# One exponential for two, LayerNorm columns in PSUM, rows turned a step earlier and two-part routing weights in a cross-attention and mixture-of-experts kernel

### What is the reference?

```python
x = x + xattn(layernorm(x), ctx, wq, wk, wv, wproj)
x = x + ffn(layernorm(x), gate_w, gate_bias, experts, shared)

def xattn(x, y, wq, wk, wv, wproj):            # 16 heads of 8, causal mask
    q, k, v = x @ wq.T, y @ wk.T, y @ wv.T     # reshaped (b, 16, s, 8)
    scores = einsum('bhqd,bhkd->bhqk', q, k) / sqrt(8)
    attn = softmax(where(mask, -inf, scores))
    return einsum('bhqk,bhkd->bhqd', attn, v).reshape(b, s, 128) @ wproj.T

def ffn(x):                                    # 32 experts of width 64, shared one of 128
    scores = sigmoid(x @ gate_w.T)
    choice = scores + gate_bias                # 4 groups of 8
    group_scores = top_k(choice.reshape(T, 4, 8), 2).sum(-1)
    masked = where(in_top_2_groups, choice, 0)
    idx = top_k(masked, 8)
    w = scores[idx] / (scores[idx].sum(-1) + 1e-20) * 2.5
    outs = (silu(x @ gate[e].T) * (x @ up[e].T)) @ down[e].T
    return sum_over_idx(w * outs) + shared_mlp(x)
```

### What was edited?

- ScalarE makes one exponential a step (float32); GpSimd copies it to float16 (`Ph`) and then subtracts.
- The second LayerNorm keeps its variance and scratch columns in PSUM (`small`), the Newton step is reordered, and VectorE ends with `offset` = -mean/sigma; ScalarE normalises the rows.
- Beside each piece of `divide` only one operation of `post` is issued on VectorE, and six (four at first) beside each piece of `shift`.
- Half 0's rows are turned at step 13 instead of 14, with three dummy matmuls ahead, and the logits go to PSUM bank 3, a bank of scores, at step 14, with the sigmoid behind them there; the table loaded ahead is the sigmoid's instead of Silu's.
- Routing weights are two float16 parts, scaled by RSCALE = 16384, which `wroute` takes back out; the dummy matmuls ahead of the turned weights are two instead of five.

```diff
 XSCALE = 4096.0
+RSCALE = 16384.0
 WSCALE = 16384.0
...
         ch = sb("ch", [P, P], F16)
-        sel = sb("sel", [3 * NE, PAIRS, P], BF16)
+        sel = sb("sel", [2 * NE, PAIRS, P], F16)
         identf = cf[:, 0:P]
...
         wsum = sb("wsum", [P, RL])
-        w3 = sb("w3", [P, RL, 3, NE], BF16)
-
-        W3T = Sm.rearrange("p b g i j -> p (b g i j)")[0:3 * NE, 0:TOK].bitcast(BF16)\
+        w2 = sb("w2", [P, RL, 2, NE], F16)
+
+        W2T = Sm.rearrange("p b g i j -> p (b g i j)")[0:2 * NE, 0:TOK].bitcast(F16)\
             .rearrange("p (f n) -> p f n", f=HALVES)
...
         LOW_ACT = 3
-        WAIT_FOR_W3 = 5
+        WAIT_FOR_ROWS = 3
+        WAIT_FOR_W2 = 2
         WPEAKS = 6
...
-        POST = {0: dict(proj=11, turn=14, logits=14.75, scored=15),
-                1: dict(proj=2, turn=7, logits=9, scored=9, w3=15)}
-
-        PER_OP_FIRST, PER_OP, PER_OP_END, PER_OP1 = 2, 5, 2, 3
+        POST = {0: dict(proj=11, normalise=13, turn=13, logits=14, scored=14),
+                1: dict(proj=2, normalise=6, turn=7, logits=9, scored=9, w2=15)}
+
+        PER_OP_FIRST, PER_OP, PER_OP1 = 4, 6, 3
...
                     pool.wait_ge(pT_psum, t - BUF + 1)
+                nc.gpsimd.tensor_copy(Ph[:, t % BUF], P32[:, t % BUF]).then_inc(rounded, 1)
+                pool.wait_ge(rounded, t + 1)
                 nc.gpsimd.tensor_tensor(Pl[:, t % BUF], P32[:, t % BUF], Ph[:, t % BUF], ALU.subtract)\
...
                 b = t % BUF
-                nc.scalar.activation(Ph[:, b], Sm[:, b], ACT.Exp, bias=bias12[:, 0:1], scale=escale[:, 0:1])
                 nc.scalar.activation(P32[:, b], Sm[:, b], ACT.Exp, bias=bias12[:, 0:1], scale=escale[:, 0:1])\
...
                 step = POST[hf]
+                if at == step["normalise"]:
+                    act.wait_ge(root_ready, hf + 1)
+                    for r in range(RL):
+                        i = nc.scalar.activation(xn2[:, hf, r], x1[:, hf, r], ACT.Identity, bias=offset[:, r:r + 1],
+                                                 scale=lny[:, r:r + 1])
+                    i.then_inc(xn2_ready, 1)
                 if at == step["turn"]:
...
                     if hf:
-                        act.wait_ge(w3_ready, hf)
-
-                    logits = ps[:, MISC, 0:RL * NE].rearrange("p (r e) -> p r e", e=NE)
+                        act.wait_ge(w2_ready, hf)
+
+                    logits = ps[:, MISC if hf else 3, 0:RL * NE].rearrange("p (r e) -> p r e", e=NE)
                     nc.scalar.activation(gs[:, :, :], logits, ACT.Sigmoid).then_inc(gscore_ready, 1)
-                if at == step.get("w3", NT):
-                    act.wait_ge(w3T_psum, hf + 1)
-                    nc.scalar.copy(W3T[:, hf], ps[0:3 * NE, MISC, 0:TOK // 2].bitcast(BF16)).then_inc(w3T_ready, 1)
+                if at == step.get("w2", NT):
+                    act.wait_ge(w2T_psum, hf + 1)
+                    nc.scalar.copy(W2T[:, hf], ps[0:2 * NE, MISC, 0:TOK // 2].bitcast(F16)).then_inc(w2T_ready, 1)
...
                 if t == NT - 3:
-                    nc.scalar.activation(warm[:, 0:1], bias12[:, 0:1], ACT.Silu)
+                    nc.scalar.activation(warm[:, 0:1], bias12[:, 0:1], ACT.Sigmoid)
                 if t in WHIGH:
...
-            def row_stats(tiles):
+            def row_stats(tiles, small=None):
                 n = len(tiles)
...
                 yield from after(i)
-                var, guess, y, t = lnv[:, 0:n], lni[:, 0:n], lny[:, 0:n], lnt[:, 0:n]
+                y = lny[:, 0:n]
+                var, t = small or (lnv[:, 0:n], lnt[:, 0:n])
+                guess = t.bitcast(I32)
                 yield from after(nc.vector.tensor_scalar(var, mv[:, 0:n, 1], EPS, None, ALU.add))
...
                 for _ in range(3):
-                    yield from after(nc.vector.tensor_tensor(t, y, y, ALU.mult))
-                    yield from after(nc.vector.scalar_tensor_tensor(out=t, in0=t, scalar=-0.5, in1=var, op0=ALU.mult, op1=ALU.mult))
+                    yield from after(nc.vector.tensor_tensor(t, var, y, ALU.mult))
+                    yield from after(nc.vector.scalar_tensor_tensor(out=t, in0=t, scalar=-0.5, in1=y, op0=ALU.mult, op1=ALU.mult))
                     yield from after(nc.vector.scalar_tensor_tensor(out=y, in0=t, scalar=1.5, in1=y, op0=ALU.add, op1=ALU.mult))
...
                 nc.vector.tensor_scalar(winv[:, :], wpow[:, :], 1.0 / (WSCALE * XSCALE), None, ALU.mult)
+                nc.vector.tensor_scalar(wroute[:, :], wpow[:, 1:2], 1.0 / (WSCALE * XSCALE * RSCALE), None, ALU.mult)
                 link(nc.vector.reciprocal(wfac[:, :], wpow[:, :]))
...
                 yield from after(nc.vector.tensor_reduce(wsum[:, :], wgt[:, :, :], axis=AX.X, op=ALU.add))
-                yield from after(nc.vector.tensor_scalar(wsum[:, :], wsum[:, :], 1e-20, 1.0 / ROUTED_SCALING, ALU.add, ALU.mult))
+                yield from after(nc.vector.tensor_scalar(wsum[:, :], wsum[:, :], 1e-20, 1.0 / (ROUTED_SCALING * RSCALE), ALU.add, ALU.mult))
                 yield from after(nc.vector.reciprocal(wsum[:, :], wsum[:, :]))
                 if hf:
-                    v.wait_ge(w3T_psum, hf)
+                    v.wait_ge(w2T_psum, hf)
                 factor = wsum[:, :].unsqueeze(2).broadcast_to([P, RL, NE])
-                nc.vector.tensor_tensor(w3[:, :, 0], wgt[:, :, :], factor, ALU.mult)
+                nc.vector.tensor_tensor(w2[:, :, 0], wgt[:, :, :], factor, ALU.mult)
                 yield from after(nc.vector.tensor_tensor(wgt[:, :, :], wgt[:, :, :], factor, ALU.mult))
-                yield from after(nc.vector.tensor_tensor(wres[:, :, :], wgt[:, :, :], w3[:, :, 0], ALU.subtract))
-                yield from after(nc.vector.tensor_copy(w3[:, :, 1], wres[:, :, :]))
-                nc.vector.tensor_tensor(w3[:, :, 2], wres[:, :, :], w3[:, :, 1], ALU.subtract).then_inc(w3_ready, 1)
+                nc.vector.tensor_tensor(w2[:, :, 1], wgt[:, :, :], w2[:, :, 0], ALU.subtract).then_inc(w2_ready, 1)
...
                                                          x_sb[:, hf].rearrange("p l d -> p (l d)"), ps[:, MISC, :], ALU.add))
-                yield from row_stats([x1[:, hf, r] for r in range(RL)])
-                for r in range(RL):
-                    i = normalise_row(xn2[:, hf, r], x1[:, hf, r], r)
-                    if r < RL - 1:
-                        yield
-                i.then_inc(xn2_ready, 1)
+                small = [ps[:, MISC, 8 * k:8 * k + RL] for k in range(2)]
+                yield from row_stats([x1[:, hf, r] for r in range(RL)], small)
+                nc.vector.scalar_tensor_tensor(out=offset[:, :], in0=mv[:, 0:RL, 0], scalar=-1.0, in1=lny[:, 0:RL],
+                                               op0=ALU.mult, op1=ALU.mult).then_inc(root_ready, 1)
                 yield
-                v.wait_ge(xn2_ready, hf + 1)
                 yield from from_step(hf, "turn")
...
                 if t >= 2:
-                    beside(divide(t - 2), stage, n)
+                    beside(divide(t - 2), stage, min(n, 1))
                 if t + 3 < NT:
...
                 some_of(stage, n)
-            beside(divide(NT - 2), stage, PER_OP_END)
-            beside(divide(NT - 1), stage, PER_OP_END)
+            beside(divide(NT - 2), stage, 1)
+            beside(divide(NT - 1), stage, 1)
             now[0] = NT
...
                     up_dst = h1 if u else hw
-                    i = nc.vector.scalar_tensor_tensor(out=up_dst[:, m % 2], in0=ps[:, 2 + m % 2, :], scalar=winv[:, 1:2],
+                    i = nc.vector.scalar_tensor_tensor(out=up_dst[:, m % 2], in0=ps[:, 2 + m % 2, :], scalar=(wroute if u else winv[:, 1:2])[:, :],
                                                        in1=sg[:, m % 2], op0=ALU.mult, op1=ALU.mult)
...
                 if at == step["turn"]:
+                    if hf == 0:
+                        pe.wait_ge(scores_used, NT - 1)
+                        kept_busy(0, WAIT_FOR_ROWS)
                     pe.wait_ge(xn2_ready, hf + 1)
...
                     pe.wait_ge(s_gw, 48)
-                    pe.wait_ge(xlow_ready, hf + 1)
+                    if hf:
+                        pe.wait_ge(xlow_ready, hf + 1)
+                    else:
+                        pe.wait_ge(xn2T_ready, hf + 1)
+                        pe.wait_ge(scores_used, NT)
                     for r in range(RL):
-                        last = mm(ps[:, MISC, NE * r:NE * (r + 1)], xn2T[:, hf, P * r:P * (r + 1)], gw[:, :],
+                        last = mm(ps[:, MISC if hf else 3, NE * r:NE * (r + 1)], xn2T[:, hf, P * r:P * (r + 1)], gw[:, :],
                                   start=True, stop=True)
                     last.then_inc(logits_psum, 1)
-                if at == step.get("w3", NT):
-                    pe.wait_ge(w3_ready, hf + 1)
+                if at == step.get("w2", NT):
+                    pe.wait_ge(w2_ready, hf + 1)
                     for r in range(RL):
```

(31 more changed lines are left out.)

### Where does the old version spend its time?

The page is one execution under the profiler, slowest core; times in us unless marked ns, Lnnn a source line. Parts: engine busy times, 40 slices in busy tenths (PEclk is TensorE's granted clock), DMA queues, the critical chain, the costliest instruction groups (busy, mean ns, idle before and its releaser), DMA issues.

```text
span 187.2 us, 4389 instructions
## 1 busy us (share of the span) xinstructions
PE 155.5 (83%) x1716; PEld 114.8 (61%) x1716; DVE 136.3 (73%) x360; ACT 103.8 (55%) x175; POOL 53.3 (28%) x70
## 2 busy tenths in 40 slices
PE   0499868889888785295698999999999999999981
PEld 0376846668777674283285766676666666666761
DVE  0549998989999969834973699768995555566661
ACT  2373758999999998769403455686124222222220
POOL 8200074253443555522411455255000000000000
PEclk9999999999999999759659999999999999999998
DMA  6970140121320120000120000000000100000002
GB/s 149 334 280 0 39 105 0 13 83 60 116 70 4 56 60 0 2 5 0 56 56 4 2 0 0 5 0 0 0 0 7 53 0 0 4 0 0 2 0 56
DMA packets 5380, 7.57 MB, mean 40 GB/s; under 512 B 2960, under 2 KB 3216, under 8 KB 5104
## 3 DMA queue, kind: packets, MB, share of 16 engines
q1 hardware_dynamic: 4672, 6.22, 11.0%
q10 hardware_dynamic: 688, 1.07, 2.2%
HBM read 5.61 MB, written 1.05 MB: 36 GB/s over the span
## 4 chain that ended last, share of the span: by engine, by line
PE 52%; DVE 21%; ACT 13%; issue 9%; DMA 3%; ACTq 1%
PE ps L1131 15%; PE ps L1108 6%; PE ps L1107 6%; PE ps L1109 6%; PE ps L923 5%; DVE mx L605 4%; PE ps L929 3%; PE ps L1120 3%; PE ps L993 3%; DMA wat<-wattn 3%; ACT P L427 3%; ACT Ph L426 2%; DVE Sm L606 2%; DVE QF L784 2%; ACT L448 1%
## 5 line engine op out<-in xcount | busy, mean ns | idle before, releaser
L541 ACT ACTIVATE sg<-ps,winv 128x512 f32<-128x512 f32 x34 | 23.4, 687 | 46.7 <-PE ps L1109 46.6
L1131 PEld LDWEIGHTS ps<-eds,hw 128*128 128x128 f32 x272 | 36.0, 195 | 8.9 <-DVE hw L894 2.9
L1131 PE MATMUL ps<-eds,hw 128*128 128x128 f32 x272 | 37.4, 281 | 1.8 <-DVE hw L894 1.0
L886 DVE SCALAR_TENSOR_TENSOR h<-ps,winv,sg 128x512 f32<-128x512 f32 x32 | 23.9, 748 | 17.4 <-ACT sg L541 17.2
L409 POOL TENSOR_TENSOR Pl<-P,Ph 128x616 f16<-128x616 f32 x16 | 21.7, 1354 | 25.4 <-ACT P L427 25.4
L1109 PE MATMUL ps<-xh,wl 128*128 128x512 f16 x68 | 26.3, 386 | 0.0
L1108 PE MATMUL ps<-xl,wh 128*128 128x512 f16 x68 | 26.1, 384 | 0.0
L1107 PE MATMUL ps<-xh,wh 128*128 128x512 f16 x68 | 26.0, 383 | 0.0
L894 DVE TENSOR_TENSOR hw<-h,ps 128x512 f32<-128x512 f32 x32 | 21.9, 684 | 4.0 <-PE ps L1120 3.3
L396 POOL TENSOR_TENSOR egu<-egu,wfac 128x256 f32<-128x256 f32 x17 | 10.5, 616 | 31.6 <-ACT wh L433 31.4
L426 ACT ACTIVATE Ph<-Sm,bias,escale 128x616 f16<-128x616 f32 x16 | 14.4, 902 | 3.1 <-DVE Sm L606 3.0
(11 more groups left out here) (139 smaller groups left out, 265.6 us busy)
## 6 DMA issues: line engine op xcount, KB each, us to landing
egu<-eg SPq DMA_DIRECT2D x1, 1088.0 KB, 7.0
egu<-eu SPq DMA_DIRECT2D x1, 1088.0 KB, 9.0
eds<-ed SPq DMA_DIRECT2D x3, 256.0 KB, 2.7
x_sb<-x SPq DMA_DIRECT2D x4, 128.0 KB, 5.1
od<-On SPq DMA_DIRECT2D x2, 256.0 KB, 2.0
CT<-od SPq DMA_DIRECT2D x2, 256.0 KB
KZ<-KF SPq DMA_DIRECT2D x6, 77.0 KB, 2.1
sel<-csel SPq DMA_DIRECT2D x1, 384.0 KB, 5.2
```

What stands on the lines that cost most here:

```text
L541: nc.scalar.activation(sg[:, n % 2], ps[:, n % 2, :], ACT.Silu, scale=winv[:, 0:1]).then_inc(silu_ready, 1)
L886: i = nc.vector.scalar_tensor_tensor(out=up_dst[:, m % 2], in0=ps[:, 2 + m % 2, :], scalar=winv[:, 1:2], in1=sg[:, m % 2], op0=ALU.mult, o ...
L1131: last = mm(ps[:, 6, P * r:P * (r + 1)], hw[:, n % 2, P * r:P * (r + 1)], eds[:, at], start=(at == 0 and r == 0), stop=(at == UNITS - 1 an ...
```

### How fast was the old version?

| | |
|---|---|
| time, median of 3 | 188.82 us (186.5 to 189.53) |
| profiled execution: its time, its span | 189.0 us, 187.2 us |
| mean granted TensorE clock | 0.961 |
| TensorE matmuls busy | 155.5 us, 83% |
| VectorE busy | 136.3 us, 73% |
| ScalarE busy | 103.8 us, 55% |
| GpSimd busy | 53.3 us, 28% |

### What was predicted before the run?

VectorE was taken to bound up to about 57 us, ScalarE 57 to 71, TensorE the feed-forward stage. Terms 1.5 + 0.7 + 2.5 + 5 + 0.3 = 10 us off 188.8, 0.7 kept back: 179.5 us, range 174.5 to 185.5.

### Did it help?

Slower: a run takes 3.3% more time than it did.

The changed kernel takes 193.46 us (median of 4, 192.47 to 194.35), the kernel before on the same chip 187.66 us (median of 4, 186.29 to 189.53). It is slower by 3.3% (ratio 1.0328, 95% interval 1.0254 to 1.0402), where 179.5 us was forecast.

The account below looks back on a forecast made before the run.

Parts of the forecast that it names:

- the feed-forward stage: From 138 to 180 us, TensorE's (42.00 of 42.00 us busy); nothing in the change shortens it, no term in the sum.
- The exponential: Attention steps: one 0.90 us activation leaves ScalarE, GpSimd gains a 0.7 us copy; 1.5 us in 57 to 71, 0.7 earlier.
- The strongest rival: GpSimd's copy costs as much as its subtraction, 16 steps stretch by 0.5 us, about 193 us; slower had 0.06.
- The tail of the attention and the gate: Second LayerNorm's operations beside divide: 2.5 us less waiting; gate with earlier rows, free bank, preloaded sigmoid table: some 5 us.
- earlier scores, earlier routing: At the gate: rows turned a step earlier and sigmoid table preloaded let real work resume sooner, within the 5 us.
- Half 1's LayerNorm: LayerNorm of the second half: perhaps 0.3 us gained.

### Why was the prediction wrong?

**The main cause.** The prediction said of the feed-forward stage only that nothing in the change shortens it, and gave its matmuls no term in the sum: their cost was taken as unchanged. That step failed. Two float16 parts in place of three bfloat16 ones make the routing matmul contract over 64 rows instead of 96, and 32 such matmuls stand between matmuls of 128 rows. Going to 64 rows and back costs TensorE 0.3 us each time: the steady unit (up, routing and down matmuls) went from 2.41 to 2.70 us, and the stage, from the first routing matmul to the end, from 87.2 to 94.6 us. With a third part of zeros, back at 96 rows, the stage of the changed kernel took 87.1 us and the kernel 186.53 us, in another job than the 193.46. With only the row count cut to 64, the stage of the kernel before took 94.5 us and the kernel 196.64 us instead of 189.16 in the same job. So the row count alone accounts for the 7.4 us, and the rest of the change did not gain enough to cover it: with the zeros, the median was 2.6 us below the kernel before and the fastest execution 1.8 us (184.26 against 186.03), where the prediction had 9.3 us (188.8 - 179.5). Two of the seven executions of the kernel before, 186.03 and 186.68 us, were as fast as that median.

32 units at 0.29 would be 9.3 us. The stage lost 7.4. Three of half 0's units near its end were already longer than the steady unit in the kernel before, 2.63, 3.10 and 2.74 us, and became 2.70, 2.79 and 2.70. The unit around half 1's LayerNorm, which the change eases, went from 3.51 to 3.14 us. What held those units up in the kernel before was not taken apart.

What the profile of before could have said: TensorE ran back to back in this stage (42.00 of 42.00 us in 138 to 180), its shapes are printed as `96*128` and `128*128`, and an edit there needed a price of its own, even one that takes rows away. What it could not say is the price, since no row of it shows a 64-row matmul among 128-row ones.

The traces show 0.1 us at each side of the 64-row matmul and 0.1 in the matmuls behind it, weight loads no longer ahead of their matmuls, and no such gap between two 64-row matmuls in a row (0.23 us) or around a 96-row one (0.22 us). The Trainium skill, "TensorEngine Tiling (Array Packing)", states under "Key Properties": "Changing tiling mode (not just tile) drains the TensorE". Under "Available Configurations" it lists 64x128 as a mode of its own beside 128x128. The gaps at both changes of row count agree with that. That this matmul ran in that mode is an inference: the traces print its shape, not a mode.

**The exponential** (forecast 2.2 us, with GpSimd's copy at 0.7 us). Right in its mechanism, a little high in size. The copy took 0.696 us and the subtraction 1.356, and GpSimd's step of 2.6 us held both. With two exponentials put back into the version with the zeros, the kernel took 188.16 us instead of 186.53, 1.6 us more.

**The strongest rival** of the prediction named 193 us, by way of a GpSimd copy as dear as its subtraction that would stretch all 16 steps of the attention. That this is near the time measured is luck: the copy was half as dear, and the projection behind the first half of the steps started 0.9 us earlier than before (67.72 against 68.61), so that way was not taken.

**The tail of the attention and the gate** (forecast 2.5 + 5 us). Wrong in size. With all of the change but the single exponential and the 64 rows, the kernel took 188.16 us beside 189.16 for the kernel before, and in the fastest executions 188.09 beside 186.03: no gain is shown. In the traces the way from the projection to the first routing matmul was 31.4 us in the kernel before (31.3 with its rows cut to 64) and 27.7 to 30.2 us in the six kernels with these parts, so 1.2 to 3.7 us less and not 7.5; but the kernel before was traced in an execution of 189.0 us, and for one near 186 the difference may be smaller. The first links held: TensorE's wait of 4.64 us for the division ahead of the weighing of step 12 was 1.03 us, and the scores came 3.5 us earlier (83.45 against 86.92). But the wait moved more than it went: over the weighings of steps 12 to 15 TensorE waited for divisions 4.64 + 2.75 = 7.4 us before and 1.03 + 1.68 + 2.11 + 1.28 = 6.1 us after. The step that failed is "earlier scores, earlier routing". TensorE takes its work in program order, and what stands ahead of the routing did not come earlier: the first up matmul started at 86.85 us instead of 85.63, as the weighing ahead of it waited 2.11 us for a division that VectorE did only behind its wait for the sigmoid and the comparisons that find each group's top two scores. Then both ups and the first down ran at the lower clock. The windows, before and then after (length, busy time of TensorE, of its weight loads, of VectorE, ScalarE and GpSimd, then the granted clock):

```profile
79.00:87.00 8.00, 7.58 (x84) 6.23 (x82) 2.73 (x11) 5.64 (x12) 2.46 (x4) 0.70 0.01 3
87.00:95.00 8.00, 4.50 (x30) 2.66 (x30) 7.36 (x41) 4.01 (x8) 2.67 (x5) 0.72 0.09 33
```

```profile
79.00:87.00 8.00, 4.22 (x77) 3.92 (x76) 4.27 (x22) 5.53 (x12) 2.06 (x4) 0.92 0.01 2
87.00:95.00 8.00, 6.72 (x34) 3.31 (x33) 6.48 (x31) 2.83 (x7) 2.65 (x5) 0.50 0.09 33
```

After, TensorE was busy for 4.22 of 8 us and was then granted 0.50, 1.2 of 2.4 GHz, for the next 8. The dummy matmuls ahead of the turned weights began at 95.50 us, as before at 95.28; being two instead of five, they took 1.39 us instead of 3.81, and this 2.4 us covers all of the 2.1 us by which routing began earlier. In these two traces the gate's lead was spent ahead of them. With the gate's operations put behind the division, TensorE waited for the routing weights instead (2.49 us) and the routing began no sooner behind the weighing of step 12 (20.7 against 20.5 us). With the dummy matmuls ahead of the turned rows taken away and the table load moved behind the normalisation, the kernel took 186.85 us beside 186.53.

**Half 1's LayerNorm** (forecast 0.3 us): at 96 rows the two units around it took 2.94 + 2.59 us instead of 3.51 + 2.40, 0.4 us less. Right.

### What carries over to other kernels?

Where TensorE runs back to back, look at the row and column counts of every matmul that an edit touches: here, cutting a contraction from 96 to 64 rows among 128-row matmuls cost 0.3 us each time, and padding with rows of zeros gave it back. An earlier result is worth only as much as the engine that uses it, working through its program in order, can start earlier; follow that engine's queue to the point of use before counting the gain.

### What did the runs show of the hardware?

- The price of going to 64 rows and back is about 0.3 us at full clock, whether the matmul is bfloat16 (0.31 and 0.32 us between starts, 0.22 around the 96-row one) or float16 (the same). Two 64-row matmuls in a row pay it once. Other row counts were not tried.
- A VectorE operation on 128x4 took 0.15 to 0.17 us beside GpSimd when one operand was in PSUM. With both operands in SBUF it took over 1 us if GpSimd's two-input subtraction had begun before it, and ended with that subtraction: 75.92 + 1.34 = 77.26 us against 75.89 + 1.35 = 77.24 in the kernel before. From the version with the zeros:

```profile
74.52 1.35 POOL L416 TENSOR_TENSOR Pl<-P,Ph 128x616 f16<-128x616 f32 x1
74.62 0.15 DVE L601 SCALAR_TENSOR_TENSOR lny<-ps,lny 128x4 f32<-128x4 f32 x1
74.81 1.08 DVE L740 SCALAR_TENSOR_TENSOR offset<-mv,lny 128x4 f32<-128x4 f32 x1
```

  The last operation of the chain, `offset`, kept both operands in SBUF and still met the subtraction here. In the trace of the changed kernel it started at 75.02 us, ahead of the subtraction at 75.15, and took 0.16 us. The Trainium skill, "GPSIMD Engine Reference", section "1. Specifications", names the SBUF interface as shared with VectorE, with contention for VectorE instructions with two SBUF inputs; the 1.08 against 0.15 us agrees.
